# Folded sums in the first layer norm, reordered last attention units, and half of a value copy moved to VectorE

**Trace summary.** One profiled execution on the slowest core, in us unless ns is written; L12 is line 12 of the kernel. 1 busy time (PEld: TensorE's weight loads), 2 busy tenths in 40 slices (PEclk: granted clock), 3 DMA queues, 4 the chain that ended last, 5 costly groups with the idle time before them and its releaser, 6 DMA issues.

```text
span 365.9 us, 6793 instructions
## 1 busy us (share of the span) xinstructions
PE 244.5 (67%) x2484; PEld 199.4 (54%) x2484; DVE 269.0 (74%) x670; ACT 137.4 (38%) x464; POOL 188.3 (51%) x170
## 2 busy tenths in 40 slices
PE   2993988000588876769475564886787998999500
PEld 1473787000577775768365454785785766666200
DVE  1355772999788876992986769776997998988670
ACT  0111332100133312126671625239886665566300
POOL 1023070577777777777777777300008146938700
PEclk9995799755699989699996969699999999999955
DMA  9989991136993333333336353432069830000297
GB/s 144 169 303 159 215 242 45 58 106 159 295 305 106 105 108 104 96 102 107 102 102 158 103 144 102 116 61 60 18 142 226 193 63 2 0 1 2 57 209 194
DMA packets 60513, 45.59 MB, mean 125 GB/s; under 512 B 38016, under 2 KB 54272, under 8 KB 60096
## 3 DMA queue, kind: packets, MB, share of 16 engines
q1 hardware_dynamic: 52160, 25.94, 33.3%
q0 software_dynamic: 6144, 16.79, 15.1%
q10 hardware_dynamic: 2176, 2.43, 3.6%
HBM read 28.49 MB, written 16.65 MB: 123 GB/s over the span
## 4 chain that ended last, share of the span: by engine, by line
DVE 37%; PE 35%; POOL 13%; issue 8%; DMA 2%; ACT 1%; SPq 0%; DVEq 0%
POOL ring L455 12%; PE ps_q L922 8%; PE ps_t L922 6%; DVE bn L650 5%; PE ps_s L929 4%; PE ps_t L1040 4%; DVE bns L837 3%; DVE vpr L878 2%; DVE ring L782 2%; DVE xn L782 2%; PE ps_s L1138 2%; PE ps_t L997 2%; DVE qt L741 2%; DVE xn L728 2%; PE ps_t L1138 2%
## 5 line engine op out<-in xcount | busy, mean ns | idle before, releaser
L455 POOL DMA_INDIRECT ring<-quads,idx x92 | 92.0, 1000 | 40.6 <-issue 27.1
L543 ACT COPY xt<-ps_t 128x512 f32<-128x512 f32 (+1 forms) x80 | 40.1, 503 | 86.2 <-PE ps_t L997 80.3
L455 POOL DMA_INDIRECT xn<-quads,idx x36 | 35.7, 991 | 11.0 <-issue 10.7
L922 PE MATMUL ps_q<-comb,xt 128*128 128x228 f32 x128 | 32.4, 379 | 8.1 <-DVE vpr L743 8.0
L922 PE MATMUL ps_q<-kvw,xt 128*128 128x128 f32 x256 | 37.1, 293 | 0.0
L922 PEld LDWEIGHTS ps_q<-kvw,xt 128*128 128x128 f32 x256 | 34.6, 210 | 0.1
L997 PE MATMUL ps_t<-kc,xn 128*128 128x128 f32 x100 | 19.0, 291 | 23.4 <-DVE xn L728 15.2
L997 PE MATMUL ps_t<-kc,ring 128*128 128x128 f32 x92 | 17.8, 325 | 22.9 <-DVE ring L786 22.6
L782 DVE TENSOR_TENSOR ring<-ring,wt 128x512 f32<-128x512 f32 x46 | 29.6, 685 | 2.7 <-DMA ring<-quads,idx 2.7
L467 POOL TENSOR_TENSOR qt<-xr,st 128x1024 f32<-128x1024 f32 x4 | 9.3, 2368 | 42.8 <-DVE st L690 42.8
L582 ACT ACTIVATE xn<-ps_s,mx 128x64 f32<-128x64 f32 x96 | 28.9, 344 | 0.9 <-DVE mx L809 0.9
(11 more groups left out here) (208 smaller groups left out, 582.9 us busy)
## 6 DMA issues: line engine op xcount, KB each, us to landing
quads<-xn SPq DMA_DIRECT2D x12, 512.0 KB, 8.1
x_dram<-xr SPq DMA_DIRECT2D x16, 256.0 KB, 4.4
xr<-in_x SPq DMA_DIRECT2D x8, 256.0 KB, 7.0
vpr<-in_rel_bias SPq DMA_DIRECT2D x1, 2048.0 KB, 8.0
xr<-in_x SPq DMA_DIRECT2D x2, 1024.0 KB, 18.6
vpr<-x_dram SPq DMA_DIRECT2D x8, 256.0 KB, 5.2
vpr<-x_dram SPq DMA_DIRECT2D x2, 1024.0 KB, 10.3
out<-vpr SPq DMA_DIRECT2D x16, 128.0 KB, 2.5
```

The costliest lines, as they stand in the source:

```text
L455: nc.gpsimd.indirect_dma_start(to[:, k].rearrange("p q f -> p (q f)"), None, quads[h].rearrange("(t c) f -> t (c f)", c=2), bass.IndirectO ...
L543: nc.scalar.copy(xt[:, n % 2, 0:k].rearrange("p k c -> p (k c)"), ps_t[:, t % 2, 0:k * P]).then_inc(t_free, 1)
L922: return nc.tensor.matmul(o, l, r, start=True, stop=True)
```

**Timings so far.**

| what | us |
|---|---|
| median of 3 runs | 367.88 (366.98 to 369.04) |
| the profiled execution | 367.65 |
| its span in the profile | 365.9 |

**Task.**

```python
def _ln_c(v, eps=1e-06):                       # first layer norm, over the channels
    m = jnp.mean(v, axis=1, keepdims=True)
    s = jnp.var(v, axis=1, keepdims=True)
    return (v - m) / jnp.sqrt(s + eps)

x = x + conv_ref(_ln_c(x), ...)                # L0_conv_ref, below
t = _to_tokens(x)
t = t + ffn_ref(_ln_t(t), W, V, gamma, beta)   # second layer norm, over f, then a recurrence
x = _from_tokens(t, x)

# conv_ref
q = Wq xc + bq
offset = tanh(Wc2 (conv5x5(q) + bc1)) * 5.0
x_sampled = grid_sample_bilinear(xc, grid + offset)
k = Wk x_sampled + bk;  v = Wv x_sampled + bv + rel_bias
attn = softmax(q k^T * SCALE);  out = (attn v) Wo^T + bo

# ffn_ref
Wx = t @ W.T; batch norm over all tokens; then
y_t = sigmoid(wx_t + y_(t-1) @ V.T)            # 64 steps
```

**Patch.** In the first layer norm of half 0, VectorE now adds the two halves of each 16-channel chunk, for `x` and for the squares, so that TensorE adds 8 matmuls of 512 columns instead of 16. ScalarE takes the root of the variance (`deviation(0)`) before it waits for the folded convolution weights instead of after, and GpSimd starts on its quarter of `xn` when VectorE has written the first quarter. Of the eight copies of value products of half 1 out of PSUM, VectorE makes the four odd ones, and waits on `t_free` keep the order in which ScalarE and VectorE give slots back. The last units, `bn2` of half 0 and its variance stand in another order in the list of steps.

```diff
--- before.py
+++ after.py
@@ -119,16 +119,15 @@
             if first <= i < first + len(parts):
                 steps += [(part, u) for part in (final if u == NU - 1 else parts)[i - first]]
     u = NU
-    steps += [("scores", u), ("softmax", u), ("values", 1, 0), ("values", 1, 1), ("bn2", 0, 0), ("exp0", u),
+    steps += [("scores", u), ("softmax", u), ("values", 1, 0), ("values", 1, 1), ("exp0", u),
               ("values", 1, 2), ("values", 1, 3), ("exp1", u), ("scores", u + 1), ("softmax", u + 1),
-              ("values", 1, 4), ("values", 1, 5), ("bn2", 0, 1), ("normalise", u), ("exp0", u + 1),
-              ("turn", u), ("exp1", u + 1), ("scores", u + 2), ("softmax", u + 2), ("bn2", 0, 2),
+              ("values", 1, 4), ("values", 1, 5), ("bn2", 0, 0), ("normalise", u), ("exp0", u + 1),
+              ("turn", u), ("bn2", 0, 1), ("exp1", u + 1), ("scores", u + 2), ("softmax", u + 2), ("bn2", 0, 2),
               ("mix", u), ("values", 1, 6), ("values", 1, 7), ("normalise", u + 1), ("residual", u), ("exp0", u + 2),
-              ("turn", u + 1), ("exp1", u + 2), ("scores", u + 3), ("softmax", u + 3), ("bn2", 0, 3),
-              ("mix", u + 1), ("normalise", u + 2), ("residual", u + 1), ("exp0", u + 3),
-              ("variance2", 0), ("turn", u + 2), ("exp1", u + 3), ("deviation2", 0),
-              ("mix", u + 2), ("normalise", u + 3, 0), ("residual", u + 2), ("normalise", u + 3, 1),
-              ("inverse2", 0), ("turn", u + 3),
+              ("turn", u + 1), ("exp1", u + 2), ("scores", u + 3), ("softmax", u + 3),
+              ("mix", u + 1), ("normalise", u + 2), ("residual", u + 1), ("exp0", u + 3), ("exp1", u + 3),
+              ("turn", u + 2), ("normalise", u + 3, 0), ("bn2", 0, 3), ("normalise", u + 3, 1), ("variance2", 0),
+              ("deviation2", 0), ("mix", u + 2), ("residual", u + 2), ("inverse2", 0), ("turn", u + 3),
               ("mix", u + 3), ("residual", u + 3)]
     steps += [("bn2", 1, part) for part in range(4)] + [("variance2", 1)]
     for g in range(8):
@@ -328,7 +327,8 @@
         N_WEIGHTS, N_LATE = 10, 7
 
         sums = [ps_s[:, 0, :], ps_s[:, 1, :]]
-        squares = [xn[:, 0], qt2[:, TOKENS:].rearrange("p (a f) -> p a f", a=N)]
+        squares = xn[:, 0]
+        folded = qt2[:, 0:4 * 512].rearrange("p (c a f) -> p c a f", c=4, f=N)
 
         def product_done(engine, g):
 
@@ -428,12 +428,11 @@
             nc.gpsimd.memset(eps, BN_EPS).then_inc(zeros_set, 1)
             nc.gpsimd.memset(zeros[:], 0.0).then_inc(zeros_set, 1)
 
-            pool.wait_ge(mean_ready, 1)
+            normalised(pool, 0, 0)
             last = slice(48, N)
             nc.gpsimd.tensor_tensor(xn[:, 0, last], xr[:, 0, last], st[:, 0, 5].unsqueeze(1).to_broadcast([P, 16, N]),
                                     ALU.subtract).then_inc(pool_chain, 1)
             pool.wait_ge(pool_chain, 5)
-            pool.wait_ge(mean_ready, 2)
             nc.gpsimd.tensor_tensor(xn[:, 0, last], xn[:, 0, last], st[:, 0, 7].unsqueeze(1).to_broadcast([P, 16, N]),
                                     ALU.mult).then_inc(xn_last, 1)
             normalised(pool, 0, 2)
@@ -520,6 +519,7 @@
             nc.scalar.copy(kvw[:], ps_t[:, 0, N:N + P])
             nc.scalar.copy(wo_bd[:], ps_t[:, 0, 192:320])
             nc.scalar.copy(v_bd[:], ps_t[:, 0, 320:448]).then_inc(t_free, 1)
+            deviation(0)
             act.wait_ge(t_full, 2)
             nc.scalar.copy(i50[:, N:QW], ps_t[0:N, 1, P:P + T50]).then_inc(t_free, 1)
             act.wait_ge(t_full, 3)
@@ -527,7 +527,6 @@
                 nc.scalar.copy(comb[N * s:N * s + N, s, N:QW], ps_t[N * s:N * s + N, 0, 0:T50])
             nc.scalar.copy(qbias[:], ps_t[:, 0, 64:64 + QW])
             nc.scalar.copy(obias[:], ps_t[:, 0, 192:194]).then_inc(t_free, 1)
-            deviation(0)
 
             def copy_rows(kind, g):
                 t, n = t_use["rows", kind, g], x_use[kind, g]
@@ -565,6 +564,9 @@
 
             def copy_values(h, n):
                 t = t_use["values", h, n]
+                if h == 1 and n % 2:
+                    return
+                act.wait_ge(t_free, t)
                 act.wait_ge(t_full, t + 1)
                 if h == 1 and n == 0:
                     act.wait_ge(y_full, NU)
@@ -667,18 +670,23 @@
                                         ALU.add).then_inc(var_ready, 1)
                 nc.vector.tensor_scalar(st[:, n % 2, 5], m, 0.5, None, ALU.mult).then_inc(mean_ready, 1)
 
-            def square(h, rows):
-
-                nc.vector.tensor_tensor(squares[h][:, rows], xr[:, h, rows], xr[:, h, rows], ALU.mult).then_inc(squared, 1)
+            def fold(c):
+
+                dve.wait_ge(x_part[c], 32)
+                a = 16 * c
+                nc.vector.tensor_tensor(folded[:, c], xr[:, 0, a:a + 8], xr[:, 0, a + 8:a + 16], ALU.add).then_inc(squared, 1)
+                sq = squares[:, a:a + 16]
+                link(nc.vector.tensor_tensor(sq, xr[:, 0, a:a + 16], xr[:, 0, a:a + 16], ALU.mult))
+                nc.vector.tensor_tensor(sq[:, 0:8], sq[:, 0:8], sq[:, 8:16], ALU.add).then_inc(squared, 1)
 
             def variance_of_sums(n):
 
                 m, d, v, q = st[:, n % 2, 0], st[:, n % 2, 1], st[:, n % 2, 2], st[:, n % 2, 3]
                 for k, (total, to) in enumerate(zip(sums, (m, v))):
-                    dve.wait_ge(sums_full, n // 2 * 2 + k + 1)
+                    dve.wait_ge(sums_full, k + 1)
                     ins = nc.vector.tensor_reduce(to, total.rearrange("p (a f) -> p f a", f=N), AX.X, ALU.add)
                     ins.then_inc(sums_read, 1)
-                dve.wait_ge(sums_read, n // 2 * 2 + 2)
+                dve.wait_ge(sums_read, 2)
                 nc.vector.tensor_scalar(st[:, n % 2, 5], m, 1.0 / N, None, ALU.mult).then_inc(mean_ready, 1)
                 link(nc.vector.scalar_tensor_tensor(d, m, 1.0 / (N * N), m, ALU.mult, ALU.mult))
                 link(nc.vector.scalar_tensor_tensor(q, v, 1.0 / N, d, ALU.mult, ALU.subtract))
@@ -709,8 +717,7 @@
             def stats1(h):
                 if h == 0:
                     for c in range(4):
-                        dve.wait_ge(x_part[c], 32)
-                        square(0, slice(16 * c, 16 * c + 16))
+                        fold(c)
                     setup()
                     variance_of_sums(0)
                 else:
@@ -836,8 +843,18 @@
                 dve.wait_ge(wx_copied, g + 1)
                 nc.vector.bn_stats(bns[:, g, :], product_rows(g)).then_inc(bns_done, 1)
 
+            def copy_values(h, n):
+
+                t = t_use["values", h, n]
+                if h == 0 or n % 2 == 0:
+                    return
+                dve.wait_ge(t_full, t + 1)
+                dve.wait_ge(t_free, t)
+                nc.vector.tensor_copy(vp[:, 2 * n:2 * n + 2].rearrange("p m o s c -> p (m o s c)"),
+                                      ps_t[:, t % 2, :]).then_inc(t_free, 1)
+
             evacuate = {"a": q_evacuate, "k": kv_evacuate, "n": lambda g: None}
-            part = {"centre_w": centre_w, "bn1": bn1, "bn2": bn2, "stats1": stats1, "norm1": norm1, "positions": positions, "sample": sample,
+            part = {"values": copy_values, "centre_w": centre_w, "bn1": bn1, "bn2": bn2, "stats1": stats1, "norm1": norm1, "positions": positions, "sample": sample,
                     "norm2": norm2, "product_stats": product_stats, "project": lambda kind, g: evacuate[kind](g),
                     "softmax": maximum, "normalise": normalise, "residual": add_residual,
                     "variance2": lambda h: variance(2 + h, h), "inverse2": lambda h: inverse(2 + h)}
@@ -922,22 +939,14 @@
                 return nc.tensor.matmul(o, l, r, start=True, stop=True)
 
 
-            def add_rows(h, rows, k, first, last):
-
-                source = (xr[:, h], squares[h])[k]
-                for a in range(rows.start, rows.stop, 8):
-                    ins = nc.tensor.matmul(sums[k], ident, source[:, a:a + 8].rearrange("p a f -> p (a f)"),
-                                           start=(first and a == rows.start), stop=(last and a == rows.stop - 8))
-                if last:
-                    ins.then_inc(sums_full, 1)
-
             pe.wait_ge(id_in, 16)
             for c in range(4):
-                rows = slice(16 * c, 16 * c + 16)
-                pe.wait_ge(x_part[c], 32)
-                add_rows(0, rows, 0, c == 0, c == 3)
-                pe.wait_ge(squared, c + 1)
-                add_rows(0, rows, 1, c == 0, c == 3)
+                for k, source in enumerate((folded[:, c], squares[:, 16 * c:16 * c + 8])):
+                    pe.wait_ge(squared, 2 * c + k + 1)
+                    ins = nc.tensor.matmul(sums[k], ident, source.rearrange("p a f -> p (a f)"),
+                                           start=(c == 0), stop=(c == 3))
+                    if c == 3:
+                        ins.then_inc(sums_full, 1)
             pe.wait_ge(w_in, 16 * N_WEIGHTS)
             pe.wait_ge(raw_in, 16 * 6)
```

**Predicted.** It took the chain through half 0's first layer norm and weight folding, where the root waits behind 50 small matmuls, as the bound. 367.9 - 6 (start) - 1 (last units) = 361; predicted 361.2 us, 8 in 10 within 357.8 to 364.8.

**Outcome.** Run time went down by 1.1%.

| | before | after |
|---|---|---|
| median of all executions, us | 369.1 (366.98 to 370.7, 14 runs) | 366.65 (362.29 to 370.54, 14 runs) |
| the profiled execution, us | 367.65 | 368.3 |
| its span in the profile, us | 365.9 | 366.5 |

The ratio of after to before is 0.9886, with a 95% interval of 0.985 to 0.9922: the kernel became 1.1% faster, 4.2 us of 369.1. This ratio leaves out executions more than 1.5% above the fastest of their kernel, five of the 14 after and the profiled one among them; among all executions the medians are 2.45 us apart, since those of the changed kernel spread over 8.3 us and those of before over 3.7 us.

What follows compares the result with a forecast made beforehand.

Steps and rivals of the forecast that it cites:

- the start: First layer norm of half 0 and weight folding: early root lets turned rows start near 31, some 6 us sooner, lasting.
- the forecast's own terms: Behind the fourth chunk of x (17.16): VectorE about 0.6 + 1.2 + 0.6 us, last matmul 0.9 to 1.7 us.
- the term of the last units: End of kernel: VectorE's copies cost about 2.8 us, partly in gaps; new order shortens waits; together 1 us gain, uncertain by 2.
- counter-case: Lower TensorE clock doubles the small matmuls' time, eating 6 us; VectorE's copies lengthen the end by 2 us: 369.9 us.

Runs made afterwards that it cites:

- The start alone: Kernel before plus only folded sums, early root and GpSimd's later start; last units in old order, ScalarE making all value-product copies: 362.21 us, ratio 0.9812.

**Why the prediction was wrong.**

It forecast 361.2 us, 6.7 us less than the 367.88 us known then: 6 us from the start and 1 us from the last attention units. The change brought 4.2 us by the ratio, and its median of 366.65 us lies outside the forecast range of 357.8 to 364.8; 1.2 us of its distance to 361.2 is the base, since the kernel before took 369.1 us over 14 runs. Below, "the stretch" is the time from the first scores of images 2 and 3 to the start of the last residual, 36.21 us before.

**The main cause: VectorE's four copies of value products lengthen the last attention units by 3.4 to 4.2 us in the traces (5.6 us in that of a longer execution, 368.3 us), and eat a large part of what the start gains.** With the old order of the last units the kernel took 362.21 us with ScalarE's copies and 364.99 us with VectorE's, on one chip and with all nine executions of the second above all four of the first; the stretch was 37.49 and 40.86 us. With the new order the same exchange gave 361.98 and 367.57 us, and 37.24 and 41.46 us of stretch (42.81 us in the longer execution). By the ratios to the kernel before (0.9812 to 0.9895, and 0.9852 to 0.9892) the copies cost 3.1 and 1.5 us; the intervals of these ratios overlap. Behind the stretch nothing is lost: from the last residual to the end all these traces have 87.9 to 88.0 us, as before.

**Right: the start, and why.** The forecast said that folding alone saves about 0.7 us, and that the early root, beside the 50 small matmuls, lets the turned rows start at about 31 us instead of 36.93. They started at 30.11 us, and the root ran at 22.36 instead of 31.44 us. The last sum was read at 20.77 instead of 22.27 us, 1.5 us earlier and not 0.7: the forecast's own terms add up to 20.5 to 21.3 us and not to the 21.5 that it gave, and the last matmul took 1.12 us at a granted clock of 1.00. It also said that the 6 us would last through the gathers: the first scores of images 2 and 3 came 5.9 us earlier in the profiled execution (5.5 to 7.4 us over all of the kernels with the new start). That this comes so near to 6 is in part luck, as the rows and the gather indices came 6.8 and 7.0 us earlier and the first gather then waited for the stores of `xn`. The start alone gave 362.21 us, a ratio of 0.9812 (0.975 to 0.9873), or 6.9 us.

**Wrong: the term of the last units.** The forecast set VectorE's copies at 4 x 0.69 = 2.8 us, "partly in its gaps", less what the new order saves, together a gain of 1 us; even its counter-case gave the copies only 2 us. In place of that gain the stretch grew by 5.3 us in the trace of a 367.36 us execution of the whole change: 1.0 us of it is there with ScalarE's copies too, and the other 4.2 us come with VectorE's. Their length was right, 0.69 us each, but where they fell was not read. Normalising sets the pace there: ScalarE and TensorE go on to the next unit's turning only when VectorE has normalised. A copy that stands in front of it delays it by its own length, and more where it has to wait for ScalarE to give the slot before it back, since what is ready behind it has to wait too. With the copies, VectorE began to normalise the first unit 12.11 us after the first scores instead of 10.30, and the second after 21.97 instead of 19.27. Other work of the same length without a wait, at the same places, made it 10.90 and 20.64 us; so at the second unit 1.4 us of the 2.7 are VectorE's own time, and the rest goes with the waits. In the time the waits are not seen apart: the kernel with that other work had a ratio of 0.9909, the whole change 0.9886 and 0.9892. ScalarE, relieved of 1.9 us of work in this stretch (29.12 to 27.21 us), stood idle for 3.4 us ahead of the first turned copies instead.

The Trainium skill, "TensorE: Matmul & The Clock Gate" (Architectural detail), calls the queues of ScalarE and VectorE strict first-in, first-out. The trace agrees: VectorE stood for 0.82 us before the third copy, though the batch statistics behind it were of data that was ready.

**Not seen: the clock at the end.** The prediction looked for TensorE's lower clock at the start, in its counter-case. There it cost nothing: the 50 small matmuls took 6.16 us before at a mean granted clock of 0.83, and 6.17 us after at 0.64. It mattered in the last units. Ahead of the first turning TensorE now stood idle for 5.0 us instead of 2.73, and the turning took 1.94 us (1.29 us where further matmuls filled the gap); the third unit's mix took 1.29 to 1.99 us instead of 1.16, and the kernel's 8 identity matmuls behind it, which only keep TensorE busy, 3.5 to 3.8 us instead of 2.05. With 26 more identity matmuls in this gap and in one of 2.8 us ahead of the third mix, on another chip, the granted clock of the stretch was 1.00 instead of 0.84 to 0.88, and the stretch was 39.40 us instead of 41.46 and 42.81 us, although VectorE's copies and their waits stayed. So of the 5.3 and 6.6 us by which the two traces of the whole change exceed the 36.21 us of before, 3.2 us are there at full clock too, and 2.1 and 3.4 us come with the lower clock. This is read from traces; in the time, 364.58 us, the filled gaps gained only 0.5 to 0.7 us by the ratios, which is within the noise.

The Trainium skill, "TensorE: Matmul & The Clock Gate" (HAM oscillation — how this bites in real kernels), describes a loop in which waits for DMA throttle the array again and again, so that each burst starts at the lower clock. The trace agrees in part: behind the 5.0 us gap the granted clock was 0.50 (1.2 GHz) for 5.5 us, and with the gap filled it was 1.00, but gaps of 2.7 to 2.9 us were followed by either level.

**The new order is not the cause, and it did not give the gain that was hoped for.** I held it to be the cause at first, since in the profiled execution the normalising stood behind the batch statistics. With the copies on ScalarE, the stretch was 37.24 us in the new order and 37.49 us in the old.

**Still open.** What sets the clock isn't shown. Ahead of the first turning TensorE stood idle for 2.7 us both in the kernel before and in the two with ScalarE's copies; the first kept a granted clock of 1.00, the others fell to 0.50 within the turning, and their stretch had 0.95. Ahead of the third mix it stood idle for 2.8 to 2.9 us in the new order, and the mix then ran at 1.00 with ScalarE's copies and at 0.86 and 0.50 in the two traces of the whole change; in the old order, behind the same gaps of 0.99, 0.27 and 0.77 us with the third turning between them, it ran at 1.00 with ScalarE's copies and at 0.50 with VectorE's. Why the executions of the changed kernel spread over 8.3 us, and those of before over 3.7, is open too: two traces of it differ by 1.35 us in the stretch along with the clock, and none is of a short execution (the shortest took 362.29 us), so what the copies cost there isn't known. Nor is it explained why the first scores of images 2 and 3 start anywhere from 234.35 to 236.26 us in kernels whose steps are alike up to there; their first gathers already start anywhere from 59.69 to 61.25 us.

**What to carry to other kernels.**

Before work is moved to another engine, look for what stands behind its new place in that engine's list and who waits for that: 0.7 us in front of the operation that both other engines wait for is not covered by gaps elsewhere, and a wait put there is passed on to everything behind it. Where two engines take turns at giving slots back through one counter, each waits for the other's place in its own list. And where TensorE's work comes in short bursts, look at the granted clock of the burst behind a gap: here the lower clock went with 2.1 and 3.4 us of the loss in two traces, but gaps of one length were followed by either level, so the length of the gap alone did not give the price.

**What the runs showed of the hardware that I had not expected.**

- 50 matmuls of 64x64 weights and 2 columns took 6.17 us at a mean granted clock of 0.64 and 6.16 us at 0.83, about 10 in each microsecond at 1.00 and at 0.50 alike: they didn't follow the clock, while 64 records of 64 columns went from 1.16 us at 1.00 to 1.99 us at 0.50.
- Work of VectorE without a wait, four times 0.69 us, delayed the second unit's normalising by 1.4 us and came with 2.9 us more in the stretch (40.12 against 37.24 us, on two chips), with the third unit's mix at 1.80 instead of 1.16 us and the identity matmuls behind it at 2.97 instead of 2.05 us, at a granted clock of 0.58 and 0.65 instead of 1.00.
